# Attention block: the query residues cut by VectorE from PSUM, the value copy one step later, another order of the steps, and a longer prologue

## The edit

- `residuals` (VectorE) no longer waits for the copy of v. After the residue of q and k it also writes the two middle parts of q, taken from PSUM less the high part. `split` (GpSimd) then writes the middle parts of k alone, and the low parts as before.
- `evacuate_v` (ScalarE) runs in the next step and waits for VectorE's read of the same PSUM bank.
- The steps of GpSimd, ScalarE, VectorE and TensorE have a new order. Among others TensorE transposes the first half's maxima right after the scores of the second half; GpSimd takes the second half's maxima at the start of the next step; the normalisation of the first kind runs four sequences ahead instead of three.
- VectorE takes the statistics of all 32 sequences, and normalises one more sequence, ahead of the first step.
- In the prologue TensorE makes ten products of 128 x 512 elements that nothing reads (`keep_busy`); the product of the gates moves behind the next sequence's q, k, v product.
- The product of the shift with W1 comes in two halves, one in step 0 and one in step 1, through one bank (`B_TOK`) instead of two.

```diff
...
 B_XT, B_QKV, B_TOK, B_CTX = 0, 1, 2, 7
 S_BANK = (3, 4)
 ST_BANK = (5, 6)
-B_SHIFT = (6, 5)
+B_MOD2 = 5
 H_BANK = (3, 4, 7, 3, 4)
 H_FIRST = (3, 4, 3, 4, 3)
...
     "w_high w_split w1_high w1_split "
     "table_ready stats moments var_ready sd_ready guessed norm_ready "
     "wat_ready t_ready t_repeated xT_done zhi_ready yT_ready qkv_done qk_high v_ready resid_ready "
-    "mid_ready stack_ready turned0 turned1 "
+    "kmid_ready qmid_ready stack_ready turned0 turned1 "
     "s_done max_done mhi mm_ready mT_done mT_ev m_placed0 m_placed1 st_done exp_done p_ready pv_done "
     "ctxT_ev tok_done rden_ready ctxn_ready back_done back_ev wp_done gated_read x1_ready stats2 "
     "t2_ready t2_repeated xT2_done zhi2_ready yT2_ready w1_done silu_done w2_done "
...
         b, p = 4 * i + u, u % 2
         pool.wait_ge(s["resid_ready"], b + 1)
         standing()
-        r = [resid[p][:, w * D:(w + 1) * D].rearrange("p (h d) -> p h d", h=H).unsqueeze(2)
-             .to_broadcast([128, H, 2, HD]) for w in range(2)]
-        g.tensor_scalar(middle_slots(p, 0), r[0], 1.0, 0.0, ALU.mult, ALU.add)
-        g.tensor_scalar(middle_slots(p, 1), r[1], 1.0, 0.0, ALU.mult, ALU.add).then_inc(s["mid_ready"], 1)
-        pool.wait_ge(s["mid_ready"], b + 1)
+        k = resid[p][:, D:2 * D].rearrange("p (h d) -> p h d", h=H).unsqueeze(2).to_broadcast([128, H, 2, HD])
+        g.tensor_scalar(middle_slots(p, 1), k, 1.0, 0.0, ALU.mult, ALU.add).then_inc(s["kmid_ready"], 1)
+        pool.wait_ge(s["kmid_ready"], b + 1)
+        pool.wait_ge(s["qmid_ready"], b + 1)
         g.tensor_tensor(slot_pair(p, Q_LOW, K_LOW), view(resid[p], 0, [[D, 2], [HD, H], [1, HD]]),
                         slot_pair(p, Q_MID, K_MID), ALU.subtract).then_inc(s["stack_ready"], 1)
...
     split(0, 0)
     repeat1(0, 2)
+    repeat1(0, 3)
     split(0, 1)
     def step(i, u, behind, more):
-        if has(3, behind, more):
-            repeat1(*later(i, u, 3))
+        if behind == 0:
+            w1_high_parts()
+        if has(-1, behind, more):
+            maxima_parts(*later(i, u, -1), 1)
         if has(-2, behind, more):
+            select(*later(i, u, -2), 0, 0)
+            select(*later(i, u, -2), 0, 1)
             select(*later(i, u, -2), 1, 0)
+        if has(0, behind, more):
+            maxima_parts(i, u, 0)
+        if has(-2, behind, more):
             select(*later(i, u, -2), 1, 1)
         if has(-4, behind, more):
             add_attention(*later(i, u, -4))
-        if behind == 0:
-            w1_high_parts()
-        if has(0, behind, more):
-            maxima_parts(i, u, 0)
-        if has(-1, behind, more):
-            select(*later(i, u, -1), 0, 0)
-            select(*later(i, u, -1), 0, 1)
-        if has(0, behind, more):
-            maxima_parts(i, u, 1)
+        if has(4, behind, more):
+            repeat1(*later(i, u, 4))
         if has(2, behind, more):
             split(*later(i, u, 2))
         if behind == 1:
...
     def evacuate_v(i, u):
         b, p = 4 * i + u, u % 2
-        act.wait_ge(s["qkv_done"], b + 1)
+        act.wait_ge(s["qmid_ready"], b + 1)
         if due(2 * b - 6):
             act.wait_ge(s["pv_done"], 2 * b - 6)
         a.copy(view(vx[u], 0, [[4 * CS, HH], [3 * CS, 2], [1, HD]]),
...
     act.wait_ge(s["vconsts"], 2)
     act.wait_ge(s["scale_ev0"], 1)
     scale_y(0, 0)
+    evacuate_high(0, 0)
+    scale_y(0, 1)
+    evacuate_v(0, 0)
     deviation(2, GROUPS[1], GROUPS[2])
-    evacuate_high(0, 0)
-    evacuate_v(0, 0)
-    scale_y(0, 1)
     evacuate_high(0, 1)
-    evacuate_v(0, 1)
     scale_y(0, 2)
     act.wait_ge(s["gates_mm"], 1)
     a.copy(gates[:, :, :], bank[B_TOK][0:NB, 0:2 * D].rearrange("p (n d) -> p n d", n=2)).then_inc(s["gates_ev"], 1)
     act.wait_ge(s["mod2_mm"], 1)
-    evacuate_shift(1, bank[B_SHIFT[1]])
-    evacuate_scale(1, bank[B_SHIFT[1]], 256)
+    evacuate_shift(1, bank[B_MOD2])
+    evacuate_scale(1, bank[B_MOD2], 256)
     def step(i, u, behind, more):
-        if has(3, behind, more):
-            normalize1(*later(i, u, 3))
+        if has(1, behind, more):
+            evacuate_v(*later(i, u, 1))
+        if has(-3, behind, more):
+            evacuate_ctx(*later(i, u, -3))
+        if more == -3:
+            hidden(0, 0, (2, 3, 4))
         if has(-2, behind, more):
             exponentials(*later(i, u, -2), 1, 0)
             exponentials(*later(i, u, -2), 1, 1)
         if more == -2:
             a.activation(table[:, :], cond_silu[:, D:D + 1], ACT.Silu)
             hidden(0, 0, (0, 1))
-            evacuate_back(*later(i, u, -3))
         if has(-1, behind, more):
             evacuate_mT(*later(i, u, -1), 1)
         if has(2, behind, more):
             evacuate_high(*later(i, u, 2))
+        if has(4, behind, more):
+            normalize1(*later(i, u, 4))
+        if has(0, behind, more):
+            evacuate_mT(i, u, 0)
         if has(-1, behind, more):
             exponentials(*later(i, u, -1), 0, 0)
-            exponentials(*later(i, u, -1), 0, 1)
-        if has(-2, behind, more):
-            evacuate_ctx(*later(i, u, -2))
-        if has(2, behind, more):
-            evacuate_v(*later(i, u, 2))
-        if more == -2:
-            hidden(0, 0, (2, 3))
-        if more == -3:
-            hidden(0, 0, (4,))
-        if has(-3, behind, more) and more != -2:
+        if has(-3, behind, more):
             evacuate_back(*later(i, u, -3))
-        if has(0, behind, more):
-            evacuate_mT(i, u, 0)
         if has(3, behind, more):
             scale_y(*later(i, u, 3))
+        if has(-1, behind, more):
+            exponentials(*later(i, u, -1), 0, 1)
         if behind == 0:
             deviation(3, GROUPS[2], NB)
             a.activation(table[:, :], cond_silu[:, D:D + 1], ACT.Exp)
...
     def residuals(i, u):
         b, p = 4 * i + u, u % 2
-        dve.wait_ge(s["v_ready"], b + 1)
         if due(b - 1):
             dve.wait_ge(s["stack_ready"], b - 1)
         hi = slot_pair(p, Q_HIGH, K_HIGH)
...
         v.tensor_tensor(resid[p][:, :].rearrange("p (w h d) -> p w h d", w=2, h=H),
                         bank[B_QKV][:, 0:2 * D].rearrange("p (w h d) -> p w h d", w=2, h=H),
                         hi, ALU.subtract).then_inc(s["resid_ready"], 1)
+        q = bank[B_QKV][:, 0:D].rearrange("p (h d) -> p h d", h=H).unsqueeze(2).to_broadcast([128, H, 2, HD])
+        v.tensor_tensor(middle_slots(p, 0), q, view(stack[p], Q_HIGH * HD, [[HS, H], [0, 2], [1, HD]]),
+                        ALU.subtract).then_inc(s["qmid_ready"], 1)
     def maxima(i, u, h):
...
                     wqkv_rest[SHIFT_LO:128, :].bitcast(F32), ALU.subtract).then_inc(s["shift_placed0"], 1)
     dve.wait_ge(s["stats"], 2)
     variance(st1, GROUPS[1], GROUPS[2])
+    residuals(0, 0)
+    scale_y(0, 1)
     inverse_deviation(2, GROUPS[1], GROUPS[2], 0)
     normalize(2, 0, "t_ready", "xT_done")
-    residuals(0, 0)
-    scale_y(0, 1)
+    normalize(3, 1, "t_ready", "xT_done")
     first_statistics(2, GROUPS[2], GROUPS[3])
     residuals(0, 1)
+    scale_y(0, 2)
+    first_statistics(3, GROUPS[3], NB)
+    dve.wait_ge(s["stats"], 4)
+    variance(st1, GROUPS[2], NB)
     def normalize2(j):
...
     def place_shift2(n):
         lo = n * (FF // 2)
-        cols, src = slice(lo, lo + FF // 2), bank[B_SHIFT[n]]
+        cols, src = slice(lo, lo + FF // 2), bank[B_TOK]
         if n == 0:
             dve.wait_ge(s["pads"], 2)
         dve.wait_ge(s["shift_mm1"], n + 1)
...
     def step(i, u, behind, more):
         if more == -1:
             scale_y2(0, 0)
-        if has(2, behind, more):
+        if has(2, behind, more) and behind > 0:
             scale_y(*later(i, u, 2))
-        if behind == 0:
-            first_statistics(3, GROUPS[3], GROUPS[3] + 8)
         if has(-4, behind, more):
             gate_attention(*later(i, u, -4))
         if has(0, behind, more):
...
         if has(-3, behind, more):
             invert_sums(*later(i, u, -3))
             divide(*later(i, u, -3))
+        if has(2, behind, more):
+            residuals(*later(i, u, 2))
         if has(0, behind, more):
             maxima(i, u, 1)
         if has(-4, behind, more):
             statistics(*later(i, u, -4))
-        if has(2, behind, more):
-            residuals(*later(i, u, 2))
         if behind == 0:
+            inverse_deviation(3, GROUPS[2], NB, 0)
             place_shift2(0)
-            first_statistics(3, GROUPS[3] + 8, NB)
-            dve.wait_ge(s["stats"], 5)
-            variance(st1, GROUPS[2], NB)
+        if behind == 1:
             place_shift2(1)
-        if behind == 1:
-            inverse_deviation(3, GROUPS[2], NB, 0)
+        if behind == 2:
             w1_low_tail()
         if more == 4:
             dve.wait_ge(s["stats2"], SOON)
...
     mmul = nc.tensor.matmul
     tr = nc.tensor.transpose
+    def keep_busy(times):
+        for _ in range(times):
+            mmul(bank[S_BANK[1]][:, :].rearrange("p (r t) -> p r t", t=128), identb[:, :],
```

(78 more changed lines are left out.)

## The computation

```python
def _ln(x):
    mu = jnp.mean(x, axis=-1, keepdims=True)
    var = jnp.var(x, axis=-1, keepdims=True)
    return (x - mu) * jax.lax.rsqrt(var + EPS)
def _modulate(x, shift, scale):
    return x * (1.0 + scale[:, None, :]) + shift[:, None, :]
def _attn(x, Wq, Wk, Wv, Wp, bp):
    q = (x @ Wq).reshape(b, t, H, HD).transpose(0, 2, 1, 3)   # k and v alike
    scores = jnp.einsum('bhqd,bhkd->bhqk', q, k) / np.sqrt(HD)
    scores = jnp.where(mask, -jnp.inf, scores)                # mask: key after query
    w = jax.nn.softmax(scores, axis=-1)
    ctx = jnp.einsum('bhqk,bhkd->bhqd', w, v).transpose(0, 2, 1, 3).reshape(b, t, d)
    return ctx @ Wp + bp
mod = jax.nn.silu(c) @ Wa + ba
sh_msa, sc_msa, g_msa, sh_mlp, sc_mlp, g_mlp = jnp.split(mod, 6, axis=1)
x = x + g_msa[:, None, :] * _attn(_modulate(_ln(x), sh_msa, sc_msa), Wq, Wk, Wv, Wp, bp)
x = x + g_mlp[:, None, :] * (jax.nn.silu(_modulate(_ln(x), sh_mlp, sc_mlp) @ W1 + b1) @ W2 + b2)
```

## Where the time went without the edit

| | before |
|---|---|
| median of three runs | 328.95 us (327.26 to 329.01) |
| profiled execution, its own time | 331.77 us |
| span of the profiled execution | 330.1 us |
| PE busy | 294.4 us (89%) |
| PE weight loads busy | 229.5 us (70%) |
| ScalarE busy | 232.5 us (70%) |
| VectorE busy | 211.4 us (64%) |
| GpSimd busy | 211.1 us (64%) |
| PE, VectorE, ScalarE, GpSimd busy in 120 to 200 us, as a share | 94%, 77%, 89%, 90% |

### Profiler output for the unedited kernel

The page is one execution under the profiler, slowest core; times in us unless marked ns, Lnnn a source line. Parts: engine busy times, 40 slices in busy tenths (PEclk is TensorE's granted clock), DMA queues, the critical chain, the costliest instruction groups (busy, mean ns, idle before and its releaser), DMA issues.

```text
span 330.1 us, 11843 instructions
## 1 busy us (share of the span) xinstructions
PE 294.4 (89%) x3574; PEld 229.5 (70%) x3574; DVE 211.4 (64%) x599; ACT 232.5 (70%) x613; POOL 211.1 (64%) x524
## 2 busy tenths in 40 slices
PE   5999459989798899999999989988789999999996
PEld 3465226766575676667667667655579999999996
DVE  6761975767576687877768768878637635344441
ACT  4331355888687899889989989866675666757572
POOL 6442275888777898999999989987563422232212
PEclk9999987999899999999999999999999999999999
DMA  2982312764735455464564956643112332313232
GB/s 78 297 189 56 64 38 39 120 96 85 120 63 110 85 104 109 81 134 85 105 108 84 109 116 91 124 86 77 20 30 42 68 59 48 71 37 70 42 66 54
DMA packets 88244, 28.57 MB, mean 87 GB/s; under 512 B 70048, under 2 KB 87891, under 8 KB 88212
## 3 DMA queue, kind: packets, MB, share of 16 engines
q1 hardware_dynamic: 88212, 28.17, 45.1%
HBM read 8.73 MB, written 2.40 MB: 34 GB/s over the span
## 4 chain that ended last, share of the span: by engine, by line
PE 50%; SPq 17%; DMA 10%; POOL 8%; issue 7%; DVE 4%; ACT 4%; POOLq 0%; ACTq 0%; DVEq 0%
PE bank L1343 12%; SPq L296 7%; SPq L286 7%; DMA qkT<-mT 6%; PE bank L1195 4%; DMA qkT<-stack 4%; PE bank L1326 3%; PE bank L1329 3%; PE bank L1328 3%; PE bank L1327 3%; PE bank L1176 3%; POOL stack L439 2%; PE bank L1115 2%; PE bank L1149 2%; PE bank L1137 2%
## 5 line engine op out<-in xcount | busy, mean ns | idle before, releaser
L860 DVE TENSOR_REDUCE mx<-bank 128x4 f32<-128x512 f32 x128 | 82.3, 683 | 30.3 <-PE bank L1149 29.9
L448 POOL TENSOR_SCALAR_AFFINE_SELECT P<-P 128x512 f32<-128x512 f32 x128 | 78.4, 638 | 19.8 <-ACT P L637 19.2
L637 ACT ACTIVATE P<-bank 128x512 f32<-128x512 f32 x128 | 70.0, 604 | 20.3 <-PE bank L1176 19.8
L734 ACT ACTIVATE hT<-bank,b1c 128x256 f32<-128x256 f32 (+1 forms) x80 | 36.5, 474 | 27.5 <-PE bank L1329 27.5
L1343 PE MATMUL bank<-w,hT 128*128 128x144 f32 (+1 forms) x320 | 41.9, 286 | 0.0
L1343 PEld LDWEIGHTS bank<-w,hT 128*128 128x128 f32 (+1 forms) x320 | 40.2, 190 | 0.0
L611 ACT CAST stack<-bank 128x432 bf16<-128x432 f32 x64 | 30.2, 525 | 13.7 <-PE bank L1121 13.2
L832 DVE SCALAR_TENSOR_TENSOR zl<-bank,scaleT,zh 128x128 fp32r<-128x128 f32 x64 | 22.4, 350 | 26.9 <-ACT zrest L588 26.7
L410 POOL COPY tn<-tn 128x32 f32<-128x32 f32 x64 | 14.1, 223 | 36.8 <-DVE tn L823 29.6
L1176 PE MATMUL bank<-qkT 56*128 56x128 bf16 x512 | 26.1, 223 | 12.7 <-DMA qkT<-mT 10.9
L1195 PE MATMUL bank<-P,vx 128*20 128x128 f32 (+1 forms) x1024 | 35.3, 279 | 0.0
(11 more groups left out here) (158 smaller groups left out, 701.9 us busy)
## 6 DMA issues: line engine op xcount, KB each, us to landing
bcg<-gates SPq DMA_DIRECT2D x64, 72.0 KB, 2.9
out<-xr SPq DMA_DIRECT2D x15, 144.0 KB, 2.8
qkT<-mT SPq DMA_DIRECT2D x128, 2.0 KB
xr<-in_x SPq DMA_DIRECT2D x1, 1152.0 KB, 7.0
xr<-in_x SPq DMA_DIRECT2D x1, 576.0 KB, 4.8
w<-in_L_cond_W SPq DMA_DIRECT2D x2, 288.0 KB
qkT<-stack SPq DMA_TRANSPOSE x32, 4.3
xr<-in_x SPq DMA_DIRECT2D x1, 432.0 KB, 3.6
```

Source lines behind the costliest of these rows:

```text
L448: g.affine_select(out=part, in_=part, compare_op=ALU.is_ge, fill=0.0, base=0, pattern=[[0, HH // 2], [1, 128]], channel_multiplier=-1).the ...
L637: a.activation(P[p][h][:, n * HH // 2:(n + 1) * HH // 2, :], bank[ST_BANK[n]][:, :].rearrange("p (h t) -> p h t", t=128), ACT.Exp, scale=S ...
L734: a.activation(hT[q][0:n, c, :], bank[h_bank(j)[c]][0:n, 0:256], ACT.Silu, bias=b1c[0:n, c:c + 1]).then_inc(s["silu_done"], 1)
L860: v.tensor_reduce(mx[:, h, n * HH // 2:(n + 1) * HH // 2], bank[k][:, :].rearrange("p (h t) -> p h t", t=128), AX.X, ALU.max)\
```

## Measured

The kernel now needs 4.4% less time.

| | before | after |
|---|---|---|
| median | 328.59 us (327.26 to 329.01, four runs) | 313.86 us (312.54 to 314.82, four runs) |
| ratio to before | | 0.9556 (95% interval 0.951 to 0.9602) |
| profiled execution, its own time | 331.77 us | 314.82 us |
| span | 330.1 us | 312.8 us |
| PE / weight loads busy | 294.4 / 229.5 us | 286.0 / 227.2 us |

What follows compares the result with a forecast made beforehand. TensorE was taken as nearest its limit in the steps, its queue stopping for maxima passing through GpSimd, ScalarE and DMA. From 329 us, 6 us (steps) and 3 us (prologue and first steps) gave 320 us; predicted 320.5 us, range 310 to 333.

Steps and rivals of the forecast that it cites:

- Three us for prologue and first steps: Prologue and first steps: half the shift product (2.5 us) and eight statistics (1.8 us) leave step 0's chain; gain 3 us.
- The unread products about repay themselves: Prologue: ten unread products cost about 4.3 us, about repaid in two modulations if they bring the fast pace forward.
- A quarter to a half of the wait for the placed maxima comes back: Steps: weight loads for scores by key wait 7.3 us in 80 us; some 0.2 us a step was expected back.
- The 6 us of the steps: Steps: some 0.2 us a step regained over about 30 steps, 6 us in all.
- GpSimd's copy: Steps: one copy of 0.46 us a step leaves GpSimd, 90% busy; VectorE, 77% busy, gets about as much.
- The other way: Steps: VectorE's longer residue delays the second half's maxima, each step grows 0.3 us, 338 us; slower had chance 0.19.
- The hidden layer stays: Hidden layer: forecast to stay as before, with no gain or loss in the sum.

## Looking back

### Why the time fell, and where the prediction was right and wrong

**The main cause** lies in the first steps. From the first maxima of sequence 0 to those of sequence 1 the kernel before took 13.1 us and the changed one 6.9 us, both with TensorE at 1.2 GHz (a product of 432 columns took 0.36 us in each); by step 3 the changed kernel was 9.0 us ahead in the profiled executions, of 17 us in all (14.7 us by the medians). Before, one step after the other waited for a chain on VectorE, while TensorE stood still. This is the chain of waits of the kernel before from 26 to 50 us (start, us, what), and ahead of it VectorE's second maxima, with its idle time before them in brackets:

```profile
32.69 1.29 DVE L860 TENSOR_REDUCE mx<-bank 128x4 f32<-128x512 f32 x2 [4.71 <-PE bank L1149]
```

```profile
29.18 1.26 PE bank L1093 x2
30.44 1.25 PE bank L1094 x2
...
33.98 0.36 DVE resid L849
...
34.38 0.47 DVE w_rest L955
...
35.37 1.79 DVE st L771 x8
...
38.28 0.47 DVE w_rest L955
...
39.27 0.35 DVE zl L832
...
46.27 0.61 DVE nmr L815
...
46.94 1.88 issue
48.82 0.35 DVE zl L832
```

The W1 shift product (5.0 us from 26.7 us) stood between the two halves of step 0's scores, so that VectorE idled 4.7 us for the second half; then VectorE placed the shift, took eight statistics and the variance, placed the other half, and only after that, 5.3 us from the residue, scaled the operand that the next q, k, v product needs. In step 1 the inverse deviation and the low part of W1's tail (one instruction of 1.89 us from 46.90 us, which the chain shows as "issue") did the same: from 46 to 50 us TensorE was busy for 0.53 us of 4. In the changed kernel the statistics run ahead of the first maxima, the shift product ends the step, the inverse deviation runs beside that product, and the tail comes in step 2. The tail also got shorter: it took 1.89 us before, where GpSimd ran an operation of 1.40 us on W1 beside it, and 0.75 us in the changed kernel, where GpSimd was idle when it started. That this is GpSimd's doing was seen in several traces, and not tested by itself.

Four runs size this.

- With the statistics and the inverse deviation alone put back into steps 0 and 1 the kernel took 317.0 us instead of 313.9.
- With the shift product alone moved behind the scores, in the kernel before, it took a ratio of 0.992 (0.9877 to 0.9963), 2.6 us less.
- With both halves of that product left together in step 0, but behind the scores, the ratio was 0.9525 (0.9414 to 0.9637) against 0.9556 with one half in each step: the halving has no effect that can be told.
- With only the new order and the late copy of v, all other parts undone, the kernel took 322.3 us: 7.1 us of the 14.7.

Which moves inside the order give its other 4.5 us was not run, but the traces show where it comes (profiled executions, us):

| stretch | before | shift product moved | order alone | changed |
|---|---|---|---|---|
| first maxima to inverse sums of sequence 0 | 31.5 | 28.7 | 26.0 | 22.4 |
| from there to those of sequence 9 | 58.1 | 57.0 | 52.1 | 53.1 |
| sequence 9 to 21 | 70.5 | 70.5 | 69.9 | 69.1 |
| sequence 21 to 31 | 57.8 | 58.0 | 60.1 | 55.9 |

So **the second cause** is the order of the steps itself, in the nine steps up to sequence 9. Each of the five undisturbed traces with the new order took 51.5 to 53.1 us there, and the two with the old one 57.0 and 58.1 us. Which of the moved stages does it stays open.

Point by point:

- *Direction and size.* Forecast: 320.5 us, in a range of 310 to 333 us. Measured: 313.86 us. The direction was right and the range held it; the gain was 14.7 us where 8.5 were forecast. What the steps gave in sum lay near its forecast by luck, as the points below show.
- *Three us for prologue and first steps.* The pieces were the right ones, the shift product and the statistics, but the term was mis-sized: 9.0 us in the profiled executions. It counted half the shift product and eight statistics, and left out what else stood on the same chain of VectorE: the variance (1.1 us), the inverse deviation (2.1 us from 44.8 to 46.9 us) and the tail (1.9 us), and that the shift product kept the second half's maxima waiting. It also gave the shift's part to the split into halves, which has no effect that can be told. And the statistics did not go where VectorE is idle: all sixteen now stand on the chain right ahead of the first maxima (3.4 us), which start at 26.73 us, and at 24.70 us with the statistics put back. They win because they left the stretch in which TensorE waits for VectorE.
- *The unread products about repay themselves.* Right. Without them the ratio was 0.9578 against 0.9556. They took 4.0 us, 0.40 us each, with the product of 432 columns ahead of them at 0.36 us; from then to about 26 us the products ran at 2.4 GHz, with a q, k, v product at 0.20 us; then the granted clock fell to 0.50 until about 46 us, and sequence 0 reached its inverse sums no earlier than without them. The Trainium skill says in "TensorE: Matmul & The Clock Gate", section "What's actually happening", that the throttled state is the default and that activity releases it. This trace agrees, with the step from 0.36 to 0.20 us behind the ten products. But the early fast pace isn't theirs alone: in one execution of the kernel before with only the shift product moved, a product of 432 columns took 0.20 us at 23.84 us with no unread product ahead of it.
- *A quarter to a half of the wait for the placed maxima comes back, 0.2 us a step.* Wrong as a mechanism. Between 120 and 200 us that wait of the weight loads was 7.3 us before and 7.4 after. With q's middle parts back on GpSimd in the changed kernel it was 8.4 us: in these single traces the moved copy gave back some 1 us, which the new order had added. The twelve steps from sequence 9 to 21 took 70.5 us before and 69.1 after, 0.11 us a step. The chain of waits of the changed kernel, 140 to 160 us, goes through the same loop of transposed maxima, DMA and scores in each step:

```profile
149.31 0.23 ACT mT L628
149.53 0.73 SPq L286
...
150.30 1.79 DMA qkT<-mT
...
152.22 0.44 PE bank L1183 x8
...
155.30 0.26 ACT mT L628
155.57 0.52 SPq L286
...
156.14 1.79 DMA qkT<-mT
...
157.97 0.44 PE bank L1183 x8
```

  The landing of a DMA of 1.8 us, its issue and the transposed maxima's copy to SBUF are in it. The landing was as long before (1.80 us at 147.76 us).
- *The 6 us of the steps* came out as 8.3 us all the same, for other reasons. The forecast was 0.2 us in each of 30 steps; measured, 5.0 of the 8.3 us came between sequence 0 and 9. One step of the kernel before took 8.3 us there, 2.4 us more than its median step of 5.9, with a single slow landing in the chain from 82 to 90 us and TensorE's clock at 0.57 in the 4 us behind it:

```profile
84.89 3.11 DMA qkT<-mT
...
88.12 0.40 PE bank L1176 x8
...
89.52 0.36 PE bank L1116
```

  That is no accident of this execution. The kernel before with only the shift product moved has it at the same step, 8.7 us with a landing of 3.16 us, in an execution of 325.87 us, below its median; and in the five undisturbed traces with the new order that step took 6.2 to 6.6 us. So it goes with the old order and is part of the gain; why the landing is slow there isn't shown. The last ten steps gave 1.9 us.
- *GpSimd's copy.* The forecast leaned on GpSimd being 90% busy. With the copy put back on GpSimd the kernel took 315.8 us, 2 us more, with 69.5 against 69.1 us in the twelve middle steps and 58.5 against 55.9 us in the last ten. GpSimd's share of the chain that ended last was 8% before, 5% in this kernel and 2% in the changed one: both order and copy took it off the chain, but in the middle steps that was worth little, as the loop above took its place.
- *The other way,* that VectorE's added 0.45 us delays the second half's maxima and each step grows by 0.3 us, did not come about. VectorE waited for those scores 9.2 us in 80 us, more than before (5.5), so it had the room. Its 338 us also lay outside the forecast's own range, which ended at 333 us.
- *The hidden layer stays:* right, 85.5 us from the last inverse sums to the end in both.

### What to carry to other kernels

In a software pipeline, one-off work put into the first steps is on the chain when an in-order engine has it ahead of the operand that the next product needs; look at the first steps by themselves, with the chain of waits, and move such work to where its engine idles, ahead of the first step, or behind the last stage that others wait for. Put the whole list of operations between two marks into the sum, not only those that the change names. Before an odd long step is called an accident of one execution, look for it in the traces of the other kernels. And work taken from a busy engine gained little in these middle steps, where the loop that set the pace ran through a DMA's landing.

### What the runs showed of the hardware

VectorE's operation on W1's tail, 16 x 576 elements with both inputs in SBUF, took 1.89 us in the kernel before and 0.75 us in the changed one, with the same shape. Before, GpSimd made the low part of W1 (1.40 us) beside it, and the copy of 32 columns behind that took 0.74 us instead of 0.21:

```profile
46.90 1.89 DVE L945 TENSOR_TENSOR w_rest<-w_tail,w_rest 16x576 fp32r<-16x576 f32 x1
```

```profile
46.78 1.40 POOL L480 TENSOR_TENSOR w_lo<-w,w_hi 128x576 fp32r<-128x576 f32 x1
48.12 0.74 POOL L410 COPY tn<-tn 128x32 f32<-128x32 f32 x1
```

In the changed kernel GpSimd was idle when the tail started, and the small cast that began beside it took 0.68 us instead of 0.19:

```profile
46.42 0.75 DVE L949 TENSOR_TENSOR w_rest<-w_tail,w_rest 16x576 fp32r<-16x576 f32 x1
```

```profile
46.55 0.68 POOL L458 CAST mm<-mx 128x8 bf16<-128x8 f32 x1 [0.25 <-DVE mx L859]
```

The other kernels bear this out. The same instruction took 0.75 us in the two others that started it with GpSimd idle, 1.90 us beside the same operation of 1.40 us, and 1.20 us in the two that started it beside an operation of 0.73 us. In each of the four slower cases it ended 0.60 to 0.62 us after GpSimd's operation had ended.

The Trainium skill states in "GPSIMD Engine Reference", section "Specifications", that GpSimd shares its SBUF interfaces with VectorE and that the two contend when a VectorE instruction has two inputs in SBUF. These rows and times agree with it; no run changed GpSimd's work beside the tail and nothing else.

The granted clock of the profile's rows reads 1.00 in the kernel before from 26 to 46 us, while the q, k, v products in that stretch take 0.36 us, and 0.20 us from 57 us on. There the durations, and not the row, show which clock the products had.
